# Attention and mixture of experts on one core: the shared network split 320 and 384, the logits with the gate matrix held, another order of loads and norms

## What was changed

- The shared network is cut into 320 and 384 hidden columns. The first half has blocks of 128, 128 and 64; for the third, 64 gate and 64 up columns stand side by side as one block of 128, so that one product makes both. The second half has three blocks of 128.
- The logits are computed with the gate matrix (16 columns, high and low) as the stationary operand and 512 tokens moving, copied by ScalarE, and transposed back in tiles of 128 tokens.
- TensorE awaits the second half's weights by piece. The down products of the last chunk of each half begin with the first two blocks.
- The y rows of tiles 4 to 7 are requested ahead of the last store of y, tile 0 is split ahead of the last copy of y, and residual rows have semaphores of their own. The x_tile and y_tile buffers lie elsewhere, and token tile 0 is loaded and split earlier.
- The gathered rows are added in other slots, the statistics and norms of chunks 0 to 2 of the second half move, and the last chunk's statistics are taken tile by tile.
- In the attention, some projections, turns, stacks, fills and split steps move by a few slots; the slots whose key sums go straight through TensorE (DIRECT) change.

```diff
-              (3, 0): 7, (3, 1): 8, (3, 2): 10, (3, 3): 11,
+              (3, 0): 7, (3, 1): 8, (3, 2): 9, (3, 3): 10,
...
-DIRECT = set(range(STEP_AT[1])) | {4, 5, 10, 11, 12, 13, 22, 24, 36, 37, 38}
-DIRECT_LAST = set(range(STEP_AT[1])) | {4, 10, 11, 12, 13, 22, 24, 30, 35, 38}
+DIRECT = set(range(STEP_AT[1])) | {4, 5, 11, 12, 13, 22, 24, 36, 37, 38}
+DIRECT_LAST = set(range(STEP_AT[1])) | {4, 5, 11, 12, 15, 22, 24, 29, 30, 38, 39}
...
-            half = slice(0, FH) if lot == 0 else slice(FH, FS)
+            half = slice(0, FIRST_H) if lot == 0 else slice(FIRST_H, FS)
...
+        def shared_chunks(half):
+
+            return [(0, P), (0, P), (MIXED, P)] if half == 0 else [(0, P)] * 3
...
-            for m, (xs, n) in enumerate(((x1T_h, 2 * E), (x1T_l, E))):
+        def pe_parts(pe, c):
...
+            for m, xs in enumerate((x1T_h, x1T_l)):
                 for k in range(KC):
-                    mm = nc.tensor.matmul(logits_ps[:, first:first + n], xs[:, k, s * P:(s + 1) * P], gw_split[:, k, 0:n],
+                    mm = nc.tensor.matmul(part_ps[0:2 * E, :], gw_split[:, k, :], xs[:, k, c * CH:(c + 1) * CH],
                                           start=(m == 0 and k == 0), stop=(m == 1 and k == KC - 1))
+            mm.then_inc(part_done, 1)
+
+        def pe_logits(pe, c):
+
+            pe.wait_ge(part_copied, c + 1)
+            for tt in range(TPC):
+                t = TPC * c + tt
+                mm = nc.tensor.transpose(logits_ps[:, 2 * E * t:2 * E * (t + 1)], part[:, c % 2, tt * P:(tt + 1) * P], ident[0:2 * E, 0:2 * E])
             mm.then_inc(logits_done, 1)
...
-                        for which, at_ in enumerate((GATE, UP)):
+                        for which in range(1 if p0 else 2):
+                            if half == 1 and c == 0 and hc == 0:
+                                pe.wait_ge(ffn_low, PIECES * (lot - 1) + which + 1)
...
+                    if hc == 0 and c == NC:
+                        for tt in range(2):
+                            pe_shared_down(pe, half, slot, c - 1, tt, range(2))
+                        if half == 0:
+                            turn_x_tile(pe, 0, 0, 0)
+                        for tt in range(2):
+                            pe_shared_down(pe, half, slot, c - 1, tt, range(2, 3))
+                        for tt in range(2, TPC):
+                            pe_shared_down(pe, half, slot, c - 1, tt, range(3))
...
-        EXTRAS_AT = [(), (), (), (3,), (4, 5), (), (9, 10), (), (11, 12, 13), (), (), ()]
-        EXTRAS_AFTER = [(0, 1, 2), (6, 7, 8), (14, 15), ()]
-        STATS_AT = [5, 7, 9]
-        NORM_AT = [5, 7, 10]
-        APPLY_AT = [6, 8, 11]
+        EXTRAS_AT = [(), (0,), (1, 2), (3,), (4, 5, 6), (7,), (10,), (), (11, 12, 13), (), (), (15,)]
+        EXTRAS_AFTER = [(), (8, 9), (14,), ()]
+        STATS_AT = [3, 6, 9]
+        NORM_AT = [5, 8, 10]
+        APPLY_AT = [5, 9, 11]
...
             dve_shared(dve, 1)
-            dve_stats(dve, NC - 1)
             final_norm(dve, NC - 1)
...
+                        if half == 1 and c == NC - 1:
+                            dve.wait_ge(down_read, n + 1)
+                            nc.vector.bn_stats(stats[:, tt], x1[:, t]).then_inc(ln_steps, 1)
...
-        ROUTER_AT = [2, 2, 3, 5]
+        ROUTER_AT = [2, 2, 4, 5]
...
+                if not has_following(g):
+                    sp.wait_ge(pv_done, SLOTS * NG)
+                    sp.wait_ge(y_stored[0], 16 * (NC * g + 2) // 2)
+                    sp.wait_ge(y_stored[1], 16 * (NC * g + 2) // 2)
+                    for t in range(TPC, 2 * TPC):
+                        load_y(sp, t)
                 store_y(g, NC - 1)
...
             each_group(act, group)
+            act_split_y(act, 0)
             act_copy_y(NG - 1, NC - 1)
             tail_scalar(act)
```

More of the change, by code:

```diff
@@ L212, in build @@
         gw_split = at("gw_split", 131200, [P, KC, 2 * E], F32R)
+        part = at("part", 201728, [2 * E, 2, CH], F32)
         wo_raw = at("wo_raw", 176128, [P, NG, D], F32)
@@ L223, in build @@
         SLOT = 4 * KC * FH + 6 * D
+        FIRST_H, SECOND_H = 2 * P + P // 2, 3 * P
+        MIXED = P // 2
+        GATE_0, UP_0, MIX_0, DOWN_0 = 0, 4 * KC * P, 8 * KC * P, 10 * KC * P
+        GATE_1, UP_1, DOWN_1 = 0, 2 * KC * SECOND_H, 4 * KC * SECOND_H
         ffn_w = at("ffn_w", 98304, [P, 2, SLOT], F32R)
+        spill = at("spill", 203776, [P, D], F32R)
         raw = at("raw", 167936, [P, SLOT // 2], F32)
@@ L286, in build @@
         y_loaded = [sem(f"y_loaded{n}") for n in range(4)]
+        x_row_loaded = [sem(f"x_row_loaded{n}") for n in range(4)]
         y_high, y_low = sem("y_high"), sem("y_low")
@@ L333, in weights_of, with raw_at @@
                 return w_gate[lot - 1], w_up[lot - 1], w_down[lot - 1]
-            half = slice(0, FH) if lot == 0 else slice(FH, FS)
+            half = slice(0, FIRST_H) if lot == 0 else slice(FIRST_H, FS)
             return sw_gate[:, half], sw_up[:, half], sw_down[half, :]
+        def raw_at(lot, piece):
+            return (0, SECOND_H * KC, RAW_AT[2])[piece] if lot == LOTS - 1 else RAW_AT[piece]
         def areas_of(lot, piece):
-            slot, first = slot_of(lot), (GATE, UP, DOWN)[piece]
+            slot, start = slot_of(lot), raw_at(lot, piece)
+            if lot == 0 and piece < 2:
+                rows_ = raw[:, start:start + KC * FIRST_H].rearrange("p (k n) -> p k n", k=KC)
+                full = [ffn_w[:, slot, f:f + 2 * KC * P].rearrange("p (k n) -> p k n", k=KC)
+                        for f in ((GATE_0, UP_0)[piece] + low * 2 * KC * P for low in range(2))]
+                mixed = [ffn_w[:, slot, f:f + KC * P].rearrange("p (k n) -> p k n", k=KC)[:, :, MIXED * piece:MIXED * (piece + 1)]
+                         for f in (MIX_0 + low * KC * P for low in range(2))]
+                return [(rows_[:, :, 0:2 * P], full), (rows_[:, :, 2 * P:FIRST_H], mixed)]
+            if lot == 0:
+                return [(raw[p0:p1, start + a:start + b], [ffn_w[p0:p1, slot, DOWN_0 + low * 3 * D + a:DOWN_0 + low * 3 * D + b] for low in range(2)])
+                        for p0, p1, a, b in ((0, P, 0, 2 * D), (MIXED, P, 2 * D, 3 * D))]
+            if lot == LOTS - 1 and piece < 2:
+                n, first = KC * SECOND_H, (GATE_1, UP_1)[piece]
+                return [(raw[:, start:start + n], [ffn_w[:, slot, first + low * n:first + (low + 1) * n] for low in range(2)])]
+            if lot == LOTS - 1:
+                return [(raw[:, start:start + 2 * D], [ffn_w[:, slot, DOWN_1 + low * 3 * D:DOWN_1 + low * 3 * D + 2 * D] for low in range(2)]),
+                        (raw[:, start + 2 * D:start + 3 * D], [ffn_w[:, slot, DOWN_1 + 2 * D:DOWN_1 + 3 * D], spill[:]])]
+            first = (GATE, UP, DOWN)[piece]
             n = KC * FH if piece < 2 else 3 * D
@@ L345, in areas_of, with stationary, shared_down, load_x_row @@
                 cuts = [(P, 0, full), (r, full, n)]
-            return [(raw[0:p, RAW_AT[piece] + a:RAW_AT[piece] + b],
+            return [(raw[0:p, start + a:start + b],
                      [ffn_w[0:p, slot, first + low * n + a:first + low * n + b] for low in range(2)]) for p, a, b in cuts]
-        def stationary(slot, at_, low, k, c0, cn):
-            first = at_ + low * KC * FH + k * FH + c0
-            return ffn_w[:, slot, first:first + cn]
+        def shared_chunks(half):
+            return [(0, P), (0, P), (MIXED, P)] if half == 0 else [(0, P)] * 3
+        def stationary(half, slot, which, low, k, hc):
+            if half == 0 and hc == 2:
+                first = MIX_0 + (low * KC + k) * P
+            elif half == 0:
+                first = (GATE_0, UP_0)[which] + (low * KC + k) * 2 * P + hc * P
+            else:
+                first = (GATE_1, UP_1)[which] + (low * KC + k) * SECOND_H + hc * P
+            return ffn_w[:, slot, first:first + P]
+        def shared_down(half, slot, low, hc):
+            p0, p1 = shared_chunks(half)[hc]
+            if half == 1 and (low, hc) == (1, 2):
+                return spill[:]
+            first = (DOWN_0, DOWN_1)[half] + (low * 3 + hc) * D
+            return ffn_w[p0:p1, slot, first:first + D]
         def load_y(sp, t):
             sp.dma_start(y_of(t), y_dram[:, :, t * P:(t + 1) * P].rearrange("g p t -> p g t")).then_inc(y_loaded[t % 4], 16)
-            sp.dma_start(x_of(t), x_rows[t * P:(t + 1) * P, :]).then_inc(y_loaded[t % 4], 16)
+        def load_x_row(sp, t):
+            sp.dma_start(x_of(t), x_rows[t * P:(t + 1) * P, :]).then_inc(x_row_loaded[t % 4], 16)
         def load_piece(sp, lot, piece):
@@ L361, in load_piece @@
                 sp.wait_ge(lot0_low, piece + 1)
-            if lot > 1:
+            if 1 < lot < LOTS - 1:
                 sp.wait_ge(ffn_low, PIECES * (lot - 2) + piece + 1)
-            src, to = weights_of(lot)[piece], raw[:, RAW_AT[piece]:]
+            if lot == LOTS - 1:
+                sp.wait_ge(ffn_low, PIECES * (lot - 2) + (2, 3, 5)[piece])
```

(92 more changed lines are left out.)

86 lines of the change are left out of this document (49 added, 37 removed).

## The computation

```python
y = attention(x, w_qkv, w_out, q_gain)            # unit-norm q and k, RoPE on half of the heads, causal
x1 = layernorm(x + y)
scores = softmax(x1 @ gate_w)                      # 512 x 8
topk_w, topk_idx = top_k(scores, 2)
g = silu(einsum('td,edh->teh', x1, w_gate)) * einsum('td,edh->teh', x1, w_up)
routed = einsum('teh,ehd,te->td', g, w_down, comb) # comb holds topk_w at topk_idx
shared = silu(x1 @ sw_gate) * (x1 @ sw_up) @ sw_down
out = layernorm(x1 + routed + shared)
```

## The kernel as it stood

| what | value |
|---|---|
| median of 3 runs | 1185.22 us (1179.02 to 1188.47) |
| profiled execution | 1184.41 us, span 1182.2 us |
| granted TensorE clock, mean | 0.975 |
| PE busy (matmuls) | 1101.3 us, 93% of the span |
| DVE / ACT / POOL busy | 637.0 / 540.0 / 356.0 us |
| HBM, both directions | 119 GB/s over the span |
| share of TensorE in the chain that ended last | 70% (DVE 10%, issue 8%, ACT 5%, POOL 3%) |

### Profiler output for the unedited kernel

How to read it: one execution, slowest core, us unless ns; L and a number is a source line. 1 busy time by engine, 2 the same in 40 slices (tenths; PEclk the granted TensorE clock), 3 DMA queues, 4 the chain that set the end, 5 groups by cost and what they waited for, 6 DMA issues and landing times.

```text
span 1182.2 us, 19338 instructions
## 1 busy us (share of the span) xinstructions
PE 1101.3 (93%) x6514; PEld 786.1 (66%) x6515; DVE 637.0 (54%) x1133; ACT 540.0 (46%) x894; POOL 356.0 (30%) x278
## 2 busy tenths in 40 slices
PE   6899999999899999999899996879999999999994
PEld 6654556545465466543478874669999999987763
DVE  4567694687646785678678461222222222223774
ACT  3467775687566776678544310112232232221222
POOL 1111111121101111116332067251666666603520
PEclk9999999999899999999899998899999999999997
DMA  5355325262343614345153028323454453312441
GB/s 179 110 144 162 112 80 144 64 169 81 90 134 107 174 32 133 95 117 156 55 191 100 1 92 320 114 72 111 152 153 144 144 162 120 105 47 86 127 141 71
DMA packets 106101, 141.66 MB, mean 120 GB/s; under 512 B 12784, under 2 KB 57328, under 8 KB 106032
## 3 DMA queue, kind: packets, MB, share of 16 engines
q1 hardware_dynamic: 89808, 103.48, 29.6%
q10 hardware_dynamic: 10944, 19.93, 5.0%
q0 software_dynamic: 5280, 17.31, 4.4%
HBM read 84.59 MB, written 56.10 MB: 119 GB/s over the span
## 4 chain that ended last, share of the span: by engine, by line
PE 70%; DVE 10%; issue 8%; ACT 5%; POOL 3%; another core or an unknown queue 1%; DMA 1%; SPq 0%; ACTq 0%; DVEq 0%; POOLq 0%
PE scores L512 13%; PE bank L1177 11%; PE scores L1226 9%; PE bank L505 7%; PE bank L1251 7%; PE scores L569 6%; PE bank L600 6%; PE scores L429 3%; ACT probs L1349 3%; PE bank L1248 2%; DVE x L876 2%; PE scores L527 1%; PE scores L1229 1%; POOL wqkv_l L1549 1%
## 5 line engine op out<-in xcount | busy, mean ns | idle before, releaser
L1349 ACT ACTIVATE probs<-scores,shift_now 128x1024 f32<-128x1024 f32 (+3 forms) x320 | 298.7, 985 | 98.5 <-PE scores L1226 49.7
L1226 PE MATMUL scores<-q_stack,k_stack 96*128 96x512 f32 (+3 forms) x640 | 203.1, 418 | 9.5 <-ACT probs L1349 4.1
L1475 DVE TENSOR_TENSOR key_sum<-key_sum,probs 128x2048 f32<-128x2048 f32 (+2 forms) x89 | 193.1, 2169 | 34.7 <-ACT probs L1349 31.4
L1226 PEld LDWEIGHTS scores<-q_stack,k_stack 96*128 96x128 f32 x640 | 112.1, 193 | 143.0 <-ACT probs L1349 81.4
L1251 PE MATMUL bank<-probs,v_sb 128*32 128x512 f32 (+3 forms) x1280 | 148.8, 536 | 0.0
L512 PE MATMUL scores<-ffn_w,xt_h 128*128 x624 | 131.9, 334 | 4.4 <-issue 4.4
L569 PE MATMUL scores<-x1T_h,ffn_w 128*128 128x512 f32 (+1 forms) x384 | 103.9, 404 | 14.8 <-issue 8.3
L979 POOL TENSOR_TENSOR ffn_w<-raw,ones 128x1408 fp32r<-128x1408 f32 (+2 forms) x36 | 71.6, 2002 | 151.7 <-PE bank L505 102.4
L512 PEld LDWEIGHTS scores<-ffn_w,xt_h 128*128 128x128 f32 x624 | 103.6, 190 | 13.0 <-issue 10.9
L569 PEld LDWEIGHTS scores<-x1T_h,ffn_w 128*128 128x128 f32 (+1 forms) x384 | 69.6, 183 | 38.9 <-issue 9.9
L790 DVE TENSOR_TENSOR ht_l<-scores,ht_h 128x256 fp32r<-128x256 f32 x39 | 16.6, 425 | 146.2 <-ACT ht_h L664 146.2
(11 more groups left out here) (213 smaller groups left out, 1770.5 us busy)
## 6 DMA issues: line engine op xcount, KB each, us to landing
q_stack<-turn_scratch SPq DMA_DIRECT2D x48, 256.0 KB, 4.0
k_stack<-turn_scratch SPq DMA_DIRECT2D x48, 256.0 KB, 4.1
x_sorted<-zeros SPq DMA_DIRECT2D x39, 256.0 KB, 4.1
y_sorted<-y_tile ACTq DMA_DIRECT2D x39, 256.0 KB, 2.1
x_tile<-x_sorted ACTq DMA_DIRECT2D x37, 256.0 KB, 2.7
turn_scratch<-turned_h SPq DMA_DIRECT2D x32, 256.0 KB, 2.5
turn_scratch<-turned_l SPq DMA_DIRECT2D x32, 256.0 KB, 2.6
raw<-w_gate SPq DMA_DIRECT2D x8, 704.0 KB
```

Of the source, the lines that this page charges most:

```text
L1226: mm = nc.tensor.matmul(scores[:, p, hh, lo:CH], k_stack[0:3 * HD, h, j * P:(j + 1) * P], q_stack[0:3 * HD, i % 2, h, lo:CH], start=True, ...
L1349: nc.scalar.activation(probs[:, slot % 4, 2 * p:2 * p + 2, lo:CH], scores[:, p, :, lo:CH], ACT.Exp, bias=shift_now[:, p:p + 1]).then_inc(e ...
L1475: nc.vector.tensor_tensor(key_sum[:, :, lo:CH], key_sum[:, :, lo:CH], probs[:, slot % 4, :, lo:CH], ALU.add).then_inc(sum_dve, 1)
```

## A guess before measuring

Behind the attention TensorE was taken to set the time, so fewer matmuls and waits come off the total: 11.7 + 3.0 + 2.7 + 5.0 + 1.9 = 24.3 us, giving 1160.9 us, stated as 1160 us, range 1147 to 1176 us.

## Timing with the edit

Change in run time: -2.6%.

The changed kernel takes 1155.07 us (median of 10 runs, 1150.01 to 1156.33) against 1185.25 us before (10 runs); the ratio is 0.974, 95% interval 0.9717 to 0.9763. The forecast was 1160 us, 1147 to 1176 us.

The account below looks back on a forecast made before the run.

Parts of the forecast that it names:

- The merged third block: Shared network's first half: gate and up in one product of 64 and 64 columns, 48 matmuls fewer at 0.243 us, 11.7 us.
- this stretch: While rows are scattered, TensorE is starved, one matmul in 1.4 us; might eat some gain, or at worst give 1213 us.
- The logits: Router logits: 12.6 us for 16 token tiles become 7.8 us of matmuls plus 1.8 us of transposes, 3.0 us less.
- The moved slots of the attention: Attention: the slots moved in its tables were put at nothing.
- The first token tile: Token tile 0, split before the last attention output is copied: TensorE's 2.7 us wait on its low part should go.
- The second half: Last stage: TensorE's 7.1 us of waits on hid_h shrink by about 5 us through spread added rows and earlier down products.
- The last statistics: Kernel's end: statistics of four tiles, 2.48 us, go along with the additions, all but one, saving 1.9 us.

## Review

### Why the total came out as forecast and two steps of it did not

The kernel went from 1185.25 to 1155.07 us because TensorE waits less, in the attention, at the start of the projection and in the second shared half, and because the matmuls behind some of those waits run at the full clock; the 48 matmuls taken out of the first shared half, the largest term of the forecast, gave almost nothing. By the stages of the two profiles, 9.2 us come from the attention, 5.0 us from the way to the first shared matmul, 12.4 us from the second half and the end, and 1.5 us from the first shared half, which lost the matmuls. With the attention's slot tables put back alone the kernel took 1159.62 us, with the second half's order put back alone 1161.39 us.

- **The merged third block, 48 matmuls or 11.7 us, counted in full: failed.** Each matmul cost what was forecast (0.236 us against 0.243 us), but their stage fell by 1.5 us only. The premise that TensorE sets the time behind the attention did not hold here. VectorE's router finds the places of the tokens, GpSimd then scatters the rows for 40.6 us, and VectorE stands still ahead of the same product until about the scatter's end, in both kernels: it went on 97.7 us after the first shared matmul before, and after 97.6 us. With 24 of the 48 matmuls put back ahead of that place the kernel took 1155.54 us, and TensorE's wait of 21.2 us was 5.6 us shorter; with half of the scatter left out it took 1132.41 us. Only the 12 matmuls of the last chunk lie behind the wait: there 36 took 8.40 us where 48 had taken 11.20 us, but the 60 between the wait and these took 2.1 us longer after the standstill of 21.2 us. The prediction had named this stretch and said that products saved ahead of it only bring TensorE to it earlier, and then summed them nevertheless.
- **The logits, 3.0 us: not parted.** They cost what was forecast, too, 1.88 us for 512 tokens where four tiles had taken 3.16 us. But what they save lies ahead of the first shared matmul: ten tiles or 7.9 us stood there before, and two chunks with their transposes or 4.6 us after; in the first shared half it is 4.7 and 4.6 us. The stage ahead of the first shared matmul fell by 5.0 us, and in it TensorE's waits for VectorE's rows rose from 1.9 to 4.7 us, so the saving may have been paid or may have gone into those waits.
- **What the saved work did bring forward ended at the router.** The experts of each token were chosen 28.8 us after the first shared matmul and not after 32.7 us; but another line of the change moved the placement behind one more product, and it began after 45.0 us in both kernels. With the placement one product earlier the kernel took 1153.51 us, which does not differ from 1155.07 us beyond the noise.
- **The moved slots of the attention, put at nothing: failed.** They are worth 8.6 us between the first and the last reading of the sums (514.2 us with the old tables put back alone, 505.6 us with the new). TensorE's waits for copies of v fell from 8.4 to 6.9 us, for VectorE's reading of the sums from 3.0 us to none, for the split weights from 1.4 to 0.2 us. Those waits stood in the trace of the kernel before, with 8.3, 3.0 and 1.4 us, and the prediction gave no reason for putting them at nothing. How the rest of the 8.6 us is shared among the tables was not parted.
- **The first token tile, 2.7 us: right in kind, too small.** The wait fell from 2.7 to 0.3 us. Behind it the first twelve matmuls took 5.3 us at a granted clock of 0.50, the lower of the two levels; without the pause they took 2.8 us at 1.00. That makes 4.9 us; with the logits and the longer waits for VectorE's rows in the same stage, what each brought of its 5.0 us is not parted.
- **The second half, 5.0 us: right in kind, too small.** Its waits fell from 8.8 to 3.3 us, and its stage by 10.7 us. TensorE's busy time for its 444 matmuls fell from 108.4 to 103.1 us, and the granted clock over the stage rose from 0.96 to 0.98: a wait is paid once as idle time and again as slow matmuls. With the order of the added rows, statistics and norms put back alone the stage took 112.2 us, so about half of the gain is the order's.
- **The last statistics, 1.9 us: about right,** the stretch behind the last matmul fell by 1.7 us.

So 11.7 us were summed for a stage that gave 1.5 us, 10.2 us too much; and 9.2 us of the attention and 10.7 - 5.0 = 5.7 us in the second half, 14.9 us together, were missing. The way to the first shared matmul, with 2.7 us for the token tile and 3.0 us for the logits, gave 5.0 us of 5.7 us. The sum of 24.3 us lies near the 28.0 us of the two spans because these misses offset each other; that is luck.

The Trainium skill, "TensorE: Matmul & The Clock Gate", Part 1, says that the clock of the array is gated to half when TensorE has been idle and comes back once it is busy. The trace agrees, with 0.50 behind the pause of 2.7 us and 1.00 without it.

### What to carry to other kernels

Before a saved product is counted, look for the wait behind it: where TensorE's work ends in a wait for another engine's chain, the saving only lengthens that wait, and a run that puts the work back at that place shows it at once. Work behind the wait is another matter, so ask on which side of it each saved product lies. A wait of TensorE is worth more than its length where the matmuls behind it run at the lower clock. Price table moves by the waits that the trace lists for their stretch, not at nothing.

### What the runs showed of the hardware

VectorE's wait under the scatter has no releaser that the profile names ("remote"; "another core or an unknown queue" in the chain). All that its product waits for in the program had come long before: in the changed kernel TensorE's products were done by 710 us and ScalarE's silu ended at 714.1 us, but VectorE went on at 730.34 us. ScalarE, too, stood 10.0 us on "issue" there, and before the change TensorE did. In that stretch the DMA engines were busy with the scatter and the loads (383 GB/s from 708 to 712 us); from 728 to 732 us nothing moved any more. With the order of the added rows put back, far behind this place, VectorE went on at 721.9 us, 4 us ahead of the scatter's end, so the scatter's end does not fix the moment. With half of the scatter left out VectorE's wait was 4.6 us and not 26.0 us, so it hangs on the scatter all the same.

What VectorE waited for stays open. Late instruction fetches are a guess that the traces do not bear out: their two instruction queues, q8 and q14, moved no packet from 699.5 to 750 us in the changed kernel, from 715.5 to 763 us in the kernel before, and from 697.5 to 746 us with the order of the added rows put back, and VectorE went on at 730.34, 744.62 and 721.88 us, in the midst of these stretches. The Trainium skill, "Advanced Engine Details and Errata", section "ISA Cache", says that an engine's instructions come in lines of 16 KB and that only two such lines are held. The profile agrees in the size for one of the two queues: q8 moved 0.74 MB in 45 packets, 16.4 KB each, and q14 0.20 MB in 24 packets. Which engine a packet served, no run here shows.
